# Turning a row factor through memory instead of by eight matrix transposes

### What does this kernel compute?

```python
h  = relu(layernorm(x))
Wh = einsum('bni,oi->bno', h, W)
si, sj = Wh @ a[0, :128], Wh @ a[0, 128:]
e  = leaky_relu(si[:, :, None] + sj[:, None, :], 0.2)
attention = softmax(where(adj > 0, e, -9e15), axis=-1)
out = x + elu(einsum('bij,bjo->bio', attention, Wh))
```

### Which lines change?

From batch 2 on, `g_col` (128 x 8) is turned by one transpose into 8 x 128, copied by ScalarE to SBUF, written by a DMA to a scratch row in memory, read back from there by a DMA into all 128 partitions, and copied by ScalarE into `g_row` in PSUM. `fill_g` remains for batches 0 and 1. SyncE issues the two DMAs ahead of the loads of x (batch n+3) and of the adjacency (batch n+2). ScalarE's `exp_of_negative_part` is split so that the copy of the turned factor stands between its halves.

```diff
+            def spread_factor(n):                       # SyncE
+                sp.wait_ge(g_turned_ready, n - SPREAD + 1)
+                sp.dma_start(g_rows[n].rearrange("o (t p) -> (o t) p", p=P), g_turned[:, :]).then_inc(g_written, 16)
+                sp.wait_ge(g_written, 16 * (n - SPREAD + 1))
+                sp.wait_ge(g_filled, n)
+                sp.dma_start(g_wide[:, :], g_rows[n].to_broadcast([P, N])).then_inc(g_spread, 16)
...
             for n in range(BATCHES):
+                if SPREAD <= n + 1 < BATCHES:
+                    spread_factor(n + 1)
                 if n + 3 < BATCHES:
                     load_x(n + 3)
                 if n + 2 < BATCHES:
...
+            def drain_turned(n):                        # ScalarE
+                act.wait_ge(g_turn_filled, n - SPREAD + 1)
+                wait(act, g_written, 16 * (n - SPREAD))
+                nc.scalar.activation(g_turned[:, :], prep[0][0:TILES, 0:P], ACT.Copy).then_inc(g_turned_ready, 1)
+
+            def copy_factor(n):
+                act.wait_ge(g_spread, 16 * (n - SPREAD + 1))
+                act.wait_ge(weighted, TILES * n)
+                nc.scalar.activation(g_row[:, :], g_wide[:, :], ACT.Copy).then_inc(g_filled, 1)
...
                 if n > 0:
+                    negative_part(n - 1)
+                if SPREAD <= n + 1 < BATCHES:
+                    drain_turned(n + 1)
+                if n > 0:
                     exp_of_negative_part(n - 1)
                 if n < LAST:
                     exp_shifted(n + 1)
                     drain_sum(n + 1)
                     mark_edges(n + 1, 2)
+                    if n + 1 >= SPREAD:
+                        copy_factor(n + 1)
                     mark_edges(n + 1, 3)
...
+            def turn_factor(n):                         # TensorE
+                pe.wait_ge(factors_ready, n + 1)
+                pe.wait_ge(drained, DRAINS * (n + 1))
+                nc.tensor.transpose(prep[0][0:TILES, 0:P], g_col[:, :], ident[:, :]).then_inc(g_turn_filled, 1)
...
                 if n > 0:
                     sum_source(n, 2)
+                    if n + 1 >= SPREAD:
+                        turn_factor(n + 1)
                     sum_source(n, 3)
                     fill_m(n + 1)
...
-                fill_g(n + 1)
+                if n + 1 < SPREAD:
+                    fill_g(n + 1)
                 finish_tiles(n)
```

More of the change, by code:

```diff
@@ L12, with graph_attention_kernel @@
 AX = mybir.AxisListType
-def graph_attention_kernel(nc, x, adj, adj_turned, params, out):
+def graph_attention_kernel(nc, x, adj, adj_turned, params, g_rows, out):
     BATCHES, P, TILES, D = x.shape
@@ L37, in graph_attention_kernel @@
     LAST = BATCHES - 1
+    SPREAD = 2
     STREAMED = TILES - 2
@@ L71, in graph_attention_kernel @@
         g_col = sb("g_col", [P, TILES])
+        g_wide = sb("g_wide", [P, N])
+        g_turned = sb("g_turned", [TILES, P])
         tiny_row = sb("tiny_row", [P, 2, NW])
@@ L106, in graph_attention_kernel @@
         g_filled, v_ready = sem("g_filled"), sem("v_ready")
+        g_written, g_spread = sem("g_written"), sem("g_spread")
+        g_turn_filled, g_turned_ready = sem("g_turn_filled"), sem("g_turned_ready")
         g_head_filled, head_weighted = sem("g_head_filled"), sem("head_weighted")
@@ L339, in mark_edges, with negative_part, exp_of_negative_part @@
                                      scale=LARGE).then_inc(edges_ready, 1)
-            def exp_of_negative_part(n):
+            def negative_part(n):
                 act.wait_ge(y_ready, n + 1)
                 nc.scalar.activation(ey[:, :], y[:, :], ACT.Relu, scale=-1.0).then_inc(neg_ready, 1)
+            def exp_of_negative_part(n):
                 act.wait_ge(neg_ready, n + 1)
@@ L680, in fill_hT @@
                 wait(pe, wh_ready if half else drained, n if half else DRAINS * n)
+                if not half:
+                    wait(pe, g_turned_ready, n - SPREAD)
                 for t in range(HT):
@@ L795, in _ @@
                 sum_source(n, 5)
-                fill_g(n + 1)
+                if n + 1 < SPREAD:
+                    fill_g(n + 1)
                 finish_tiles(n)
             pe.wait_ge(smax_ready, 1)
+            pe.wait_ge(g_turned_ready, BATCHES - SPREAD)
             nc.tensor.transpose(prep[0][:, 0:P], smax_all[:, 0:1].to_broadcast([P, P]), ident[:, :]
@@ L858 @@
         args.append(nc.dram_tensor(f"in_{name}", value.shape, mybir.dt.from_np(value.dtype), kind="ExternalInput").ap())
+    args.append(nc.dram_tensor("g_rows", (batches, 1, nodes), FP32, kind="Internal").ap())
     args.append(nc.dram_tensor("out", rows.shape, FP32, kind="ExternalOutput").ap())
```

### Where does the old version spend its time?

How to read it: one execution, slowest core, us unless ns; L and a number is a source line. 1 busy time by engine, 2 the same in 40 slices (tenths; PEclk the granted TensorE clock), 3 DMA queues, 4 the chain that set the end, 5 groups by cost and what they waited for, 6 DMA issues and landing times.

```text
span 164.0 us, 3386 instructions
## 1 busy us (share of the span) xinstructions
PE 154.4 (94%) x1349; PEld 152.9 (93%) x1349; DVE 138.2 (84%) x253; ACT 108.2 (66%) x158; POOL 60.7 (37%) x43
## 2 busy tenths in 40 slices
PE   7989999999999999999999999999999999999900
PEld 7979999999999999999999999999999999999900
DVE  1849978999989988999889988999889448997880
ACT  3189869869958499449948598549949866050350
POOL 2435030453462606371453516280454026312220
PEclk9999999999999999999999999999999999999985
DMA  5999999999999994499709992599311000300321
GB/s 164 316 412 425 425 422 416 418 418 420 428 412 367 421 420 184 143 401 420 318 6 342 416 418 110 178 402 424 152 56 76 0 0 2 132 0 0 134 93 41
DMA packets 7794, 42.32 MB, mean 258 GB/s; under 512 B 864, under 2 KB 1504, under 8 KB 3808
## 3 DMA queue, kind: packets, MB, share of 16 engines
q1 hardware_dynamic: 7776, 42.08, 64.5%
HBM read 37.88 MB, written 4.19 MB: 257 GB/s over the span
## 4 chain that ended last, share of the span: by engine, by line
PE 91%; DVE 4%; ACT 2%; issue 1%; DVEq 0%
PE acc L717 67%; PE prep L693 8%; PE prep L682 4%; PE acc L757 4%; PE g_row L709 4%; DVE xn L609 1%; PE prep L700 1%; DVE num L589 1%; DVE hT L595 1%; PE prep L702 1%; DVE y L602 1%; ACT y L397 1%; PE prep L717 1%; ACT wh L315 1%; DVE rden L593 0%
## 5 line engine op out<-in xcount | busy, mean ns | idle before, releaser
L717 PE MATMUL acc<-v,weights 128*128 128x129 f32 x1008 | 118.6, 275 | 0.0
L717 PEld LDWEIGHTS acc<-v,weights 128*128 128x128 f32 x1008 | 115.4, 192 | 0.5 <-issue 0.2
L481 DVE SCALAR_TENSOR_TENSOR weights<-g_row,q_col,edges 128x1024 f32<-128x1024 f32 x63 | 78.1, 1273 | 4.1 <-PE g_row L709 4.0
L338 ACT ACTIVATE edges<-adj_cols 128x2048 bf16<-128x2048 int32 x31 | 59.0, 1907 | 24.4 <-DVE weights L481 22.4
L248 POOL TENSOR_TENSOR v<-wh,b_col 128x1032 f32<-128x1032 f32 (+2 forms) x9 | 15.4, 1720 | 40.4 <-ACT b_col L332 40.4
L254 POOL TENSOR_TENSOR y<-num,rden 128x1024 f32<-128x1024 f32 x7 | 13.3, 1896 | 23.6 <-DVE rden L505 23.6
L260 POOL TENSOR_TENSOR res<-ey,xs 128x1024 f32<-128x1024 f32 x7 | 16.5, 2356 | 14.0 <-DVE ey L509 14.0
L243 POOL TENSOR_TENSOR rstd<-var,neg_half 128x8 f32<-128x8 f32 (+1 forms) x9 | 13.5, 1503 | 14.6 <-DVE var L443 14.2
L454 DVE SCALAR_TENSOR_TENSOR xn<-xs,stats,rstd 128x128 f32<-128x128 f32 x64 | 18.0, 340 | 0.3 <-POOL rstd L243 0.3
L693 PE MATMUL prep<-w_all,hT 128*128 128x130 f32 x128 | 15.9, 276 | 0.1
L693 PEld LDWEIGHTS prep<-w_all,hT 128*128 128x128 f32 x128 | 15.0, 191 | 0.4 <-ACT hT L300 0.3
(11 more groups left out here) (52 smaller groups left out, 78.8 us busy)
## 6 DMA issues: line engine op xcount, KB each, us to landing
adj_cols<-in_adj_turned SPq DMA_DIRECT2D x31, 1024.0 KB, 13.0
xs<-in_x SPq DMA_DIRECT2D x7, 512.0 KB, 5.8
out<-res SPq DMA_DIRECT2D x7, 512.0 KB, 3.0
adj_cols<-in_adj_turned SPq DMA_DIRECT2D x2, 512.0 KB, 6.6
xs<-in_x SPq DMA_DIRECT2D x2, 256.0 KB, 2.9
out<-xn SPq DMA_DIRECT2D x2, 192.0 KB, 3.1
w_all<-in_params SPq DMA_DIRECT2D x1, 129.0 KB, 3.7
out<-xn SPq DMA_DIRECT2D x2, 64.0 KB, 3.8
```

What stands on the lines that cost most here:

```text
L338: nc.scalar.activation(edges[:, 2 * c:2 * c + 2], adj_cols[:, slot], ACT.Relu, scale=LARGE).then_inc(edges_ready, 1)
L481: nc.vector.scalar_tensor_tensor(weights[:, jt], g_row[:, :], q_col[:, n % 2, jt:jt + 1], edges[:, jt], ALU.max, ALU.min).then_inc(weighte ...
L717: return nc.tensor.matmul(bank_of(i, n), weights[:, jt, i * P:(i + 1) * P], v[:, n % 2, jt], start=jt == 0 and (i % 3 == 0 or alone), stop ...
```

### How fast was the old version?

| what | before |
|---|---|
| time, median of 3 runs (lowest to highest) | 165.16 us (164.92 to 165.16) |
| the profiled execution's own time | 165.9 us |
| its span | 164.0 us |
| TensorE matmul busy | 154.4 us, 94% |
| VectorE busy | 138.2 us, 84% |
| ScalarE busy | 108.2 us, 66% |
| GpSimd busy | 60.7 us, 37% |
| share of TensorE in the chain that ended last | 91%, of it `fill_g` 4% |

### What was predicted before the run?

TensorE bounded the stages before; after, the factor's round trip would, at about 20.1 us against 18.10. 165.2 us plus 8.5 (11 us of lag, about 2.5 vanishing) gave near 173.5 us, range 167 to 180.

### What happened to the run time?

The kernel now needs 4.6% more time.

| what | before | after |
|---|---|---|
| time, median (lowest to highest), 4 runs each | 165.07 us (164.92 to 165.16) | 172.74 us (171.72 to 173.70) |
| the profiled execution's own time, its span | 165.9, 164.0 us | 171.72, 169.7 us |

The ratio is 1.0465, 95% interval 1.0389 to 1.0541: 4.7% slower. The two profiled executions differ by 5.8 us where the medians differ by 7.7; no trace shows the other 1.9 us.

A forecast was written before the change was run, and what follows sets the result against it.

The forecast's parts named there:

- The transposes leave TensorE, yet it is no longer the limit: Six stages: one transpose replaces eight, alone saving about 4.5 us, but the factor's round trip sets the stage, about 20.1 us.
- ScalarE has the turned factor in SBUF some 13 us into the stage, and its copy into `g_row` takes 1.04 us; from there VectorE runs to its next fourth tile without slack: Batch 4's stage: turned factor in SBUF at about 96.5, copy of 1.04 us ending near 103.6, then VectorE without slack.
- Write 2.5 us, read 3.5 us, 6.0 together: The row's two DMAs through memory: estimated 2.5 plus 3.5 us, so the row lands near 102.5.
- A lag of about 2 us in five stages and under 1 us in the sixth, 11 us in all: Six stages: loop of about 20.1 us against 18.10, about 2 us late in five, under 1 us in the sixth.
- About 2.5 us of it vanish in VectorE's lead over TensorE: Of the 11 us of lag, about 2.5 us is absorbed because VectorE runs ahead of TensorE.
- The adjacency loads start some 12 us later, but the first piece lands about when it is wanted: SyncE's adjacency loads: issued some 12 us later, with the first piece still landing about when wanted.
- If the row came in time, a stage would fit in 17.5 us and the kernel end near 162 us: Strongest opposite case: write and read under 3.5 us, loop within 17.5 us, near 162 us; faster by over 0.2%: chance 0.08.

### Why the prediction came out right, and which of its terms did not

The kernel became 4.7% slower, 172.7 us against 165.1, and the prediction of 173.5 us was near. The main cause is the one it named: the row of factors comes back from memory after VectorE wants it, and the way there starts from VectorE's own fourth tile of weights, so that the delay recurs in every stage. It is a ring: from VectorE's fourth tile over ScalarE's marking of edges, the factors, the write, the read and the copy into `g_row` back to VectorE and its next fourth tile, 19.68 us in the stage of batch 4, which took 19.67. With the copy into `g_row` fed from data already in SBUF, and all the rest of the change in place, the kernel took 165.05 us: the wait for the row is worth the whole loss of 7.7 us. Shortening the ring at either of two other places agrees: 167.0 us with the read no longer waiting for its write, 165.97 us with the factor no longer behind the second of the four pieces of edges.

- *The transposes leave TensorE, yet it is no longer the limit.* Right: TensorE's share of the chain that ended last fell from 91% to 31%.
- *ScalarE has the turned factor in SBUF some 13 us into the stage, and its copy into `g_row` takes 1.04 us; from there VectorE runs to its next fourth tile without slack.* Measured 12.9 us, 1.03 us and no slack (8.38 us). These came straight from rows of the trace before.
- *Write 2.5 us, read 3.5 us, 6.0 together.* Measured 1.2 and, at the median, 4.2 us: 5.4, and 5.7 in the stage of batch 4. The write was taken from a 64 KB store of 3.8 us, and took half the estimate. The read took 3.5 us only the one time that no load was issued behind it, and 3.9 to 4.5 us the other five times. By the Trainium skill, "DMA: Bandwidth & Descriptors", section "Anatomy of one DMA — SWDGE (gpsimd) path", a DMA issued from GpSimd costs about 2.0 us plus its bytes at 436 GB/s, which makes an estimate of 2.0 us for the write and 3.2 us for the read; these DMAs, issued from SyncE, took 1.2 and 4.2 us, so the trace agrees with neither.
- *A lag of about 2 us in five stages and under 1 us in the sixth, 11 us in all.* Measured +1.6, +1.3, +1.2, +1.5, +0.9 and, in the sixth, -0.6 us: 6.0 us. This term was too large: in the stage of batch 4 the ring was 19.7 us and not 20.1, and the stage of before 18.17 and not 18.10, so that the lag was 1.5 us.
- *About 2.5 us of it vanish in VectorE's lead over TensorE.* The prediction drew this from no row. About 0.75 us vanished: batch 7 started 6.45 us later (0.45 us of it from before batch 1), and the span ended 5.7 us later.
- That the sum came so near is in part luck. Two of its terms were too large and partly cancelled; 8.5 us were forecast, the traces show 6.0 less 0.75, or 5.25 us, and the medians differ by 7.7 us, of which the traces leave some 1.9 us unexplained. The cause was right; the terms were not that exact.
- *The adjacency loads start some 12 us later, but the first piece lands about when it is wanted.* Right: the x load went out 14.5 us into the stage of batch 4 and not 2.2, and ScalarE waited up to 2.3 us for the adjacency at a place where it had waited 2.3 us for VectorE before. The kernel before with its loads held back as late took 165.31 us, 1.0006 of before (0.9987 to 1.0025).
- *If the row came in time, a stage would fit in 17.5 us and the kernel end near 162 us.* In no kernel tried without the wait did this come. With no wait for the row it took 165.05 us; with the transpose also moved behind the two products that give the shift m of the next batch 168.1; with the loads also put back in front 164.62. TensorE had seven transposes less to do in each stage, some 0.9 us, but a stage still took 18.08 us in the first and 18.06 us in the last, by a second ring: VectorE's tiles and its copies of the sums, TensorE's next sums, the shift, VectorE again. In the first VectorE waited 1.26 us for the shift; in the last only 0.56 us, but its ELU met GpSimd's product for v and took 2.00 us in place of 1.21. Without those 0.79 us the last ring would be near 17.3 us, and TensorE was busy for 17.67 us of the stage; so a stage of 17.3 to 17.7 us is an estimate that no run tested, and whether 162 us is out of reach stays open.
- Not foreseen: the loads hang on the turned factor, too. Once the row is out of the ring this matters: the later transpose made ScalarE wait 3.5 to 4.8 us in four stages for the adjacency (168.1 us), and putting the loads back in front returned 3.5 us. But there the 4 KB write waited behind the loads, 4.5 to 8.6 us from its issue to the read's in five of six cases. That kernel doesn't wait for the row; by these numbers one that did would get it later still.

### What carries over to other kernels?

Work moved from the busiest engine to a path through memory is paid by latency, and a latency counts in every iteration when its start waits for the same engine that waits for its end: follow the path from its last input to its first use, add the engine's own stretch back to that input, and compare the sum with the iteration. Relieving an engine that is busy all the time gains only as far as the next ring is shorter; here it was 18.06 to 18.08 us beside 18.10 in the two kernels without the wait for the row where it was read, so next to nothing was won. Before loads are put behind a new transfer in one queue, see what that transfer waits for; before a small transfer is put behind loads, count the time that it stands behind them.

### What did the runs show of the hardware?

A 4 KB write from SBUF to memory let the DMA that waited for it be issued 1.2 us after its own issue, in each of six cases in the changed kernel, while 512 KB read from one 4 KB row into 128 partitions took 3.5 to 4.5 us to land. With a batch's loads (4 to 4.5 MB) issued in front, the same write held the read back for longer; SyncE's timeline in the kernel of 164.62 us, with the loads in front and the transpose behind the shift's products:

```profile
60.90 0.30 SPq L204 DMA_DIRECT2D g_rows<-g_turned  x1
68.12 0.33 SPq L207 DMA_DIRECT2D g_wide<-g_rows  x1
```

That is 7.2 us, and 4.5 to 8.6 us in five of six cases; in the sixth, with no loads ahead in that batch, it is 1.2 us again.

VectorE's ELU, 1.21 us in the kernels before and after, took 2.00 us where GpSimd's product for v had started first and overlapped it by 0.9 us. The Trainium skill, "SBUF — State Buffer", section "Who interferes with whom", says that a VectorE instruction with two SBUF inputs and a GpSimd instruction that reads SBUF exclude each other, the later one waiting until the first is done. VectorE's and GpSimd's timelines in the same kernel bear this out:

```profile
80.16 1.91 POOL L263 TENSOR_TENSOR v<-wh,b_col 128x1032 f32<-128x1032 f32 x1 [6.25 <-ACT b_col L347]
81.15 2.00 DVE L542 SCALAR_TENSOR_TENSOR ey<-ey,y 128x1024 f32<-128x1024 f32 x1
```

GpSimd ends at 82.07, and the ELU 1.08 us after that, nearly its whole undisturbed length. With the second piece of edges marked later the overlap was 0.48 us, and the ELU took 1.57 us and again ended 1.09 us after GpSimd.
